# Embedding with indices spread by DMA and its layer norms inside the embedding loop, in a small language-model tower

**Profile.** The page is one execution under the profiler, slowest core; times in us unless marked ns, Lnnn a source line. Parts: engine busy times, 40 slices in busy tenths (PEclk is TensorE's granted clock), DMA queues, the critical chain, the costliest instruction groups (busy, mean ns, idle before and its releaser), DMA issues.

```text
span 231.0 us, 5040 instructions
## 1 busy us (share of the span) xinstructions
PE 206.6 (89%) x1786; PEld 106.4 (46%) x1786; DVE 164.4 (71%) x448; ACT 143.2 (62%) x262; POOL 81.8 (35%) x190
## 2 busy tenths in 40 slices
PE   7799989658897698999998979899799999999995
PEld 7545547535455264646464636342243242332324
DVE  5688799668875566696685494849849848965663
ACT  2578771264766268767677855677766876657660
POOL 5407055007441663637389818449200000000000
PEclk9999999599999979999999999999999999999999
DMA  1380000000000000000000000015457155345402
GB/s 18 93 133 3 1 3 3 0 0 3 0 3 0 4 0 3 0 3 1 3 0 3 6 0 3 0 42 206 130 168 211 40 162 147 103 136 147 134 0 45
DMA packets 14712, 11.29 MB, mean 49 GB/s; under 512 B 9294, under 2 KB 10586, under 8 KB 14682
## 3 DMA queue, kind: packets, MB, share of 16 engines
q1 hardware_dynamic: 14302, 10.94, 17.5%
q10 hardware_dynamic: 386, 0.04, 0.1%
HBM read 9.80 MB, written 1.18 MB: 48 GB/s over the span
## 4 chain that ended last, share of the span: by engine, by line
PE 59%; DVE 22%; ACT 7%; issue 7%; POOL 4%; ACTq 0%; DVEq 0%; POOLq 0%
PE bank L1484 8%; PE bank L1379 7%; PE bank L1343 6%; PE bank L1331 4%; PE bank L1275 4%; DVE gy L882 4%; PE bank L1317 3%; PE bank L1351 3%; PE bank L1294 3%; PE bank L1208 3%; PE bank L1493 2%; PE bank L1230 2%; PE bank L1217 2%; PE bank L1177 2%; PE bank L1266 2%
## 5 line engine op out<-in xcount | busy, mean ns | idle before, releaser
L1141 ACT ACTIVATE hid<-bank,b_f,down 128x512 f32<-128x512 f32 x64 | 46.6, 772 | 18.9 <-PE bank L1379 18.9
L1484 PE MATMUL bank<-hid,w 128*64 128x512 f32 x128 | 34.5, 617 | 0.2 <-ACT hid L1141 0.2
L882 DVE SCALAR_TENSOR_TENSOR gy<-bank,b_f,gateb 128x512 f32<-128x512 f32 x32 | 23.7, 747 | 15.3 <-PE bank L1484 15.3
L719 DVE TENSOR_TENSOR ql<-bank,qh 128x512 f16<-128x512 f32 x32 | 21.8, 688 | 15.9 <-ACT qh L1032 15.9
L681 DVE TENSOR_TENSOR om<-bank,causal 128x512 f32<-128x512 f32 x32 | 20.5, 683 | 6.1 <-PE bank L1294 6.0
L1038 ACT ACTIVATE aT<-bank,down 128x512 f32<-128x512 f32 x32 | 20.2, 684 | 7.0 <-PE bank L1331 7.0
L1379 PE MATMUL bank<-xT,w_hi 128*128 128x512 f16 x64 | 24.5, 383 | 0.0
L1379 PE MATMUL bank<-xT,w_lo 128*128 128x512 f16 x64 | 24.3, 379 | 0.0
L1032 ACT ACTIVATE qh<-bank 128x512 f16<-128x512 f32 x32 | 19.0, 597 | 8.5 <-PE bank L1275 8.5
L1294 PE MATMUL bank<-qh,sTm 64*64 64x256 f16 x128 | 13.5, 273 | 7.5 <-DVE ql L719 2.9
L1331 PE MATMUL bank<-om,s 64*64 64x256 f32 x256 | 17.5, 389 | 0.0
(11 more groups left out here) (232 smaller groups left out, 460.6 us busy)
## 6 DMA issues: line engine op xcount, KB each, us to landing
gateb<-gate_d SPq DMA_DIRECT2D x64, 128.0 KB, 3.0
out_dram<-res SPq DMA_DIRECT2D x8, 128.0 KB, 1.9
w_raw<-in_L_ffn_W_dram SPq DMA_DIRECT2D x2, 256.0 KB
q_raw<-in_L_attn_Q_dram SPq DMA_DIRECT2D x2, 128.0 KB, 3.8
w<-in_L_ffn_W_dram SPq DMA_DIRECT2D x1, 256.0 KB
e_raw<-in_L_attn_E_dram SPq DMA_DIRECT2D x1, 128.0 KB
gate_d<-gT SPq DMA_DIRECT2D x4, 32.0 KB, 1.8
hid<-in_itok_BS_dram SPq DMA_DIRECT2D x5, 16.0 KB
```

Source lines behind the costliest of these rows:

```text
L719: dve.tensor_tensor(ql[:, u, n, :], q_bank(g, n)[:, :], qh[:, u, n, :], ALU.subtract).then_inc(q_used, 1)
L882: dve.scalar_tensor_tensor(out=gy[:, u, k, :], in0=bank[3 + k][:, :], scalar=b2_f[:, k:k + 1], in1=gateb[:, u, k, :], op0=ALU.add, op1=ALU ...
L1141: act.activation(hid[:, e, :], bank[e % 2][:, :], ACT.Gelu, bias=b1_f[:, e:e + 1], scale=down[:, 1:2]).then_inc(hid_ready, 1)
L1484: mm = pe.matmul(bank[3 + k][o:o + D, :], w2[:, 2 * k + par, :], hid[:, 2 * k + par, :], start=True, stop=True)
```

**Timings so far.**

- Time, median of 3: 233.97 us (233.76 to 236.84)
- Profiled execution: 232.75 us, its span 231.0 us
- Mean granted TensorE clock: 0.978 of full
- PE busy: 206.6 us, 89%
- VectorE (DVE) busy: 164.4 us, 71%
- ScalarE (ACT) busy: 143.2 us, 62%
- GpSimd (POOL) busy: 81.8 us, 35%
- Chain that ended last: PE 59%, DVE 22%, ACT 7%, issue 7%, POOL 4%

**Computes.**

```python
# N = 32 * 128 = 4096 tokens, D = 64
combined = concat([E_et[x], E_fc[i1], E_sc[i2], E_of[i3], E_tt[i4], E_rc[i5]], axis=-1)   # 6 x 16 wide
w_q = clip(round(W / (mean(|W|) + 1e-8)), -1, 1) * mean(|W|)        # ternary weights
h = layer_norm(combined @ w_q.T + b) * gamma + beta                 # first layer norm
s = layernorm(h)                                                    # second: no scale, no shift
h = h + attn(s, Q, E)       # r = sum over heads of ((s Q_h) s^T * tril) (s E_h^T), no softmax
x = layernorm(layernorm(h)) # third; the second of the two is the expert block's own, with its gamma, beta
h = h + top2_experts(x)     # 8 experts, gelu, gates by softmax of the top 2 logits
```

**Patch.** The indices go to the core as a 96x256 tile, GpSimd casts them to bf16, and they are written to a DRAM buffer; from there DMAs with a broadcast read write them to the 64 or 128 partitions that compare with them, in four blocks of groups, while the indices of group 0 are spread straight from the input. The matmuls that spread indices, ScalarE's copies and the selection matrix are gone. One comparison makes two chunks of a one-hot. Mean and variance of the three norms are finished with bn_aggr on VectorE; GpSimd no longer computes those of the second. GpSimd applies both norms of groups 0 and 1 too, which begins inside the embedding loop, where groups 0 to 3 get their statistics of the first norm; groups 4 to 7 get them during attention. The folding of biases on TensorE stands inside the attention of group 0, and the load of w2 has a semaphore of its own.

```diff
...
+    CHUNK = [0, 3, 1, 2]
+    TOKENS = [[(2, 0), (3, 1)], [(0, 0), (1, 0), (4, 1), (5, 1)]]
+    BLOCK = [(0, 1), (1, 3), (3, 5), (5, 7), (7, 8)]
+    block_of = [0, 1, 1, 2, 2, 3, 3, 4]
...
+            for n, a in enumerate(idx):
+                sp.dma_start(idx_i[16 * n:16 * n + 16, :], a.rearrange("(a b) s -> a (b s)", a=16)).then_inc(s_idx, 16)
             sp.wait_ge(emb_zero, 1)
             for n in range(3, 6):
                 load_table(sp, n)
-            for n, a in enumerate(idx):
-                sp.dma_start(idx_i[n:n + 1, :], a.rearrange("(a b) s -> a (b s)", a=1)).then_inc(s_idx, 16)
+            sp.wait_ge(idx_ready, 1)
+            sp.dma_start(idx_d.rearrange("n (a x) -> (n a) x", a=16), idx_h[:, :]).then_inc(s_idx_d, 16)
+            sp.wait_ge(s_idx_d, 16)
+
+            def spread_tokens(b):
+                x = slice(BLOCK[b][0] * GC, BLOCK[b][1] * GC)
+                for k in range(2):
+                    for n, j in TOKENS[k]:
+                        r, rows = place[n][1], tables[n].shape[0]
+                        sp.dma_start(token[k][r:r + rows, j, x],
+                                     idx_d[n:n + 1, x].broadcast_to([rows, x.stop - x.start])).then_inc(s_token[k][b], 16)
+
+            sp.wait_ge(token_zero, 1)
+            spread_tokens(1)
             sp.dma_start(q_raw[0:D, :, :], Q.rearrange("h i j -> i h j")).then_inc(s_q, 16)
             sp.dma_start(q_raw[D:P, :, :], Q.rearrange("h i j -> i h j")).then_inc(s_q, 16)
+            spread_tokens(2)
             sp.dma_start(gam[:, :], gamma.rearrange("(a n) -> a n", a=1).broadcast_to([P, D])).then_inc(s_gam, 16)
             sp.dma_start(bet[:, :], beta.rearrange("(a n) -> a n", a=1).broadcast_to([P, D])).then_inc(s_gam, 16)
+            spread_tokens(3)
+            spread_tokens(4)
...
+            pool.memset(token[1][64:P, 1, :].bitcast(I32), 0).then_inc(token_zero, 1)
+            pool.wait_ge(s_idx, 96)
+            pool.wait_ge(token_zero, 1)
+            pool.tensor_copy(idx_h[:, :], idx_i[:, :]).then_inc(idx_ready, 1)
...
-            convert(1)
...
-            def h_variance(g):
...
+                pool.wait_ge(h2_var, y)
                 lc.settle()
-                step(pool.tensor_tensor(m, f(1), f(4), ALU.add))
-                step(pool.tensor_tensor(d, f(1), f(4), ALU.subtract))
-                step(pool.tensor_tensor(v, f(2), f(5), ALU.add))
-                step(pool.tensor_scalar(m, m, 0.5, None, ALU.mult))
-                step(pool.tensor_tensor(d, d, d, ALU.mult))
-                step(pool.tensor_scalar(d, d, 0.25, None, ALU.mult))
-                step(pool.tensor_scalar(v, v, 1.0 / D, None, ALU.mult))
-                step(pool.tensor_tensor(v, v, d, ALU.add))
...
-            pool.wait_ge(ln1_ready, 1)
+            embed_norm(0)
             embed_norm(1)
+            normal(0)
+            keep(0, 0)
             embed_norm(2)
-            h_variance(2)
-
-
-            pool.memset(minus_half[:, :], -0.5).then_inc(pool_ln3, 1)
+            normal(1)
             for g in range(NG - 1):
-                if g >= 1:
-                    keep(g + 1, (g + 1) % 2)
+                keep(g + 1, (g + 1) % 2)
                 if g + 2 < NG:
                     normal(g + 2)
-                if g == 1:
-                    pool.wait_ge(ln1_ready, 2)
                 if g + 3 < NG:
                     embed_norm(g + 3)
-                    h_variance(g + 3)
...
+            def one_hot(g, u, k):
+                j = 2 - 2 * k
+                dve.wait_ge(s_token[k][block_of[g]], 16 * len(TOKENS[k]))
+                src = first_token[:, j:j + 2, :] if g == 0 else token[k][:, :, g * GC:(g + 1) * GC]
+                dve.tensor_scalar(hot[:, u, j:j + 2, :], src, row_id[:, 1 - k:2 - k],
+                                  None, ALU.is_equal).then_inc(hot_ready, 1)
+
+            one_hot(0, 0, 0)
+            dve.wait_ge(tab_hi, 1)
             product = bank[6][:, 0:NC * D].rearrange("p (c d) -> p c d", d=D)
-            link(dve.tensor_copy(tab[:, :, 0, :], product))
             dve.tensor_tensor(tab_f[:, :, :], product, tab[:, :, 0, :], ALU.subtract).then_inc(z_read, 1)
-            dve.wait_ge(z_read, 1)
-            link(dve.tensor_copy(tab[:, :, 1, :], tab_f[:, :, :]))
-            dve.tensor_tensor(tab[:, :, 2, :], tab_f[:, :, :], tab[:, :, 1, :], ALU.subtract).then_inc(tab_ready, 1)
-
-
-            def one_hot(g, u):
-                for c in range(NC):
-                    if c == 0:
-                        dve.wait_ge(spread, g * NC + 1)
-                        src = bank[0][:, :]
-                    else:
-                        dve.wait_ge(copied, g * 3 + c)
-                        src = idx_c[:, u, c, :]
-                    dve.tensor_scalar(hot[:, u, c, :], src, row_id[:, c:c + 1], None, ALU.is_equal).then_inc(hot_ready, 1)
+            one_hot(0, 0, 1)
...
+                dve.wait_ge(z_stats, (g + 1) * TG)
+                for t in range(TG):
+                    tt = bass.ds(g * TG + t, 1)
+                    dve.bn_aggr(row(mv1[:, tt, :]), row(stats[:, tt, :])).then_inc(z_var, 1)
+
+            def z_deviation(g):
+
+                dve.wait_ge(z_sd, g + 1)
+                dve.reciprocal(rstd1[:, tiles(g)], sd1[:, tiles(g)]).then_inc(ln1_ready, 1)
...
-            def moments(stats, mean, a, b):
...
+                dve.wait_ge(h_stats, (g + 1) * TG)
+                for t in range(TG):
+                    tt = bass.ds(g * TG + t, 1)
+                    dve.bn_aggr(row(mv2[:, tt, :]), row(hstats[:, tt, :])).then_inc(h_var, 1)
...
-            def first_normal(g):
...
-            dve.wait_ge(s_wgt, N_WGT)
-            dve.tensor_copy(beta_row[:, :], fb[0:D, 0:1].broadcast_to([D, P])).then_inc(beta_ready, 1)
-            dve.wait_ge(zt_done, NG - 3)
-            one_hot(NG - 2, 0)
...
+            next_hots(1)
+            next_hots(2)
+            dve.wait_ge(s_q, 32)
+            dve.tensor_reduce(peak[:, 0:1], q_raw[:, :, :], AX.XY, ALU.max,
+                              apply_absolute_value=True).then_inc(s_peak, 1)
+            z_moments(0)
+            next_hots(3)
             dve.wait_ge(s_amax, 1)
             scales(0, 1)
-            embed_scalars(0, NA, 1, 1)
-            dve.wait_ge(zt_done, NG - 2)
-            one_hot(NG - 1, 1)
+            z_deviation(0)
+            z_moments(1)
+            next_hots(4)
+            z_deviation(1)
             dve.wait_ge(q_hi_ready, 1)
             dve.scalar_tensor_tensor(out=q_lo[:, :], in0=q_raw[:, :, :].rearrange("p h j -> p (h j)"),
                                      scalar=up[:, 0:1], in1=q_hi[:, :], op0=ALU.mult,
                                      op1=ALU.subtract).then_inc(q_ready, 1)
-            dve.wait_ge(s_gam, 32)
-            z0, h0 = z[:, 0:TG, :], h[:, 0:TG, :]
-            ch.done(dve.tensor_tensor(z0, z0, over(mean1, 0, TG), ALU.subtract))
-            ch.settle()
-            ch.done(dve.tensor_tensor(z0, z0, over(rstd1, 0, TG), ALU.mult))
-            ch.settle()
-            ch.done(dve.tensor_tensor(z0, z0, gam[:, :].unsqueeze(1).broadcast_to([P, TG, D]), ALU.mult))
-            ch.settle()
-            ch.done(dve.tensor_tensor(h0, z0, bet[:, :].unsqueeze(1).broadcast_to([P, TG, D]), ALU.add))
-            ch.settle()
+            z_moments(2)
+            next_hots(5)
+            z_deviation(2)
             h_moments(0)
+            z_moments(3)
+            next_hots(6)
+            deviation(0)
+            z_deviation(3)
             h_moments(1)
-            dve.wait_ge(h_stats, 2 * TG)
-            moments(hstats, mean, 0, 2 * TG)
-            add_eps(0, 2 * TG)
-            z_moments(NG - 4)
-            dve.wait_ge(batch_sd, 2)
-            ch.done(dve.reciprocal(rstd[:, 0:2 * TG], tmp2[:, 0:2 * TG]))
-            ch.settle()
-            first_normal(0)
-            dve.wait_ge(s_pool, 3)
-            first_normal(1)
+            next_hots(7)
+            s_lower(0)
+            deviation(1)
+            h_moments(2)
+            s_lower(1)
...
+                dve.wait_ge(h2_stats, (g + 1) * TG)
+                for t in range(TG):
+                    tt = bass.ds(g * TG + t, 1)
+                    dve.bn_aggr(row(mv3[:, tt, :]), row(stats[:, tt, :])).then_inc(h2_var, 1)
...
+                if 0 < g and g + 3 < NG:
+                    z_deviation(g + 3)
...
-                if first:
-                    z_moments(NG - 3)
-                    z_moments(NG - 2)
-                if g == 1:
-                    dve.wait_ge(z_stats, NT)
-                    moments(stats, mean1, NA, NT)
-                    add_eps(NA, NT)
+                if left >= 4:
+                    z_moments(g + 4)
...
+            dve.wait_ge(s_wgt, N_WGT)
+            dve.tensor_copy(beta_row[:, :], fb[0:D, 0:1].broadcast_to([D, P])).then_inc(beta_ready, 1)
             for n in range(HP):
                 q_lower(0, 0, n)
             m_lower(0, 0)
-            h_moments(2)
             attend(0, 0, first=True)
...
```

(127 more changed lines are left out.)

263 lines of the change are left out of this document (69 added, 194 removed).

**Forecast.** VectorE was taken to bound the embedding loop: 37.5 us against 43.02 wins 5.5, late norms another 1.5, the folding pays for itself, experts unchanged; sum 7 us, 234.0 to 227.0 us, range 221.0 to 232.5.

**Effect.** The edit cost 4.5% of the run time.

The changed kernel took 245.02 us (median of 4, 244.77 to 245.93) against 234.13 us before (median of 4), a ratio of 1.0446 with a 95% interval of 1.0363 to 1.0529: slower, where 227.0 us and faster was forecast. Its profiled execution took 245.19 us, its span 243.5 us.

A forecast was written before the change was run, and what follows sets the result against it.

The forecast's parts named there:

- two chunks of a one-hot: Embedding loop: two chunks at once, 128x1024, priced at 0.7 us, below twice the 421 ns of one chunk.
- VectorE's 9 us of lone norms: In front of the first turn: VectorE does both norms of groups 0 and 1 alone; they move between groups.
- the late norms: Attention: norms of groups 4 to 7 no longer hold up groups 1 and 2, another 1.5 us won.
- four statistics and four aggregations: Embedding loop on VectorE: six sets of moments at 0.15 us an operation, 7.2 us in all.
- the experts: Expert part of the kernel: claimed to stay as it is.
- so what bounds the loop is VectorE: Embedding loop: with the norms moved, VectorE's work sets the time to s_lower(0), 37.5 us against 43.02, 5.5 us won.
- all its waits: Embedding loop: VectorE's waits up to the lower half of s of group 0, put at 2 us.
- It can't start group 1 before ... 14 us: Embedding loop: VectorE starts group 1 at 14 us, after indices are converted, written to DRAM and spread.
- The 3.0 us taken from the spread of the gates: Index DMAs: a like spread of 128 KB lands in 3.0 us; three transfers in line support the start time.
- fold_beta ... some 3 us ..., but the wait for GpSimd's variance ... goes, which I take to pay for it: Group 0's attention: folding biases adds some 3 us, paid for by losing the wait for group 2's variance at 52.29.
- The rival named in the forecast: No gain, 236 us: index traffic delays weights, VectorE's bn_aggr and one-hots cost twice the price; within 2% 0.22, slower 0.08.

**Why the prediction was wrong.**

**The outcome.** The kernel became 11 us slower (245.0 against 234.1 us, ratio 1.0446, interval 1.0363 to 1.0529), where 7 us faster was forecast. The main cause is one that the forecast didn't have: group 0's first layer norm moved to GpSimd, behind an idle stretch that follows GpSimd's partition_all_reduce (the maximum of Q over the partitions). That stretch is taken here for a load of code. In the kernel before it took 7.0 us of otherwise idle time; in the changed one it lies on the path and takes 11.4 us. With the all_reduce replaced by a copy both the stretch and its wait are gone, and the kernel took 238.65 us, 6.4 us less. Of the edits made to the changed kernel itself, only those that removed or shortened this stretch won time.

The folding of biases inside the first attention and statistics put in front of an addition that TensorE waits for come next. Each was moved in the kernel without the load, and won 5.0 and 2.8 us; both together left 230.4 us (ratio 0.9767). By the ratios against the kernel before on the same chip the three weigh 5.1, 7.1 and 3.7 us, and the last two together 10.8; so load and folding are of one size, and which is the larger isn't settled. That the stretch belongs to the all_reduce is shown; that it is a load of code is a reading of it.

**What was right.** VectorE's 9 us of lone norms in front of the first turn (TensorE's step that opens attention) did go (both norms of group 0 and the second of group 1; the forecast says both of groups 0 and 1), and so did the wait for the late norms: the stretch from group 1's first mask on VectorE to group 2's fell from 15.7 to 12.1 us, 3.6 us where 1.5 was forecast. Operations were priced high rather than low: two chunks of a one-hot 0.57 us (0.7 forecast), four statistics and four aggregations 1.0 us a set (1.2 forecast). The part behind the first mask of group 7, mostly the experts, grew by 1.0 us only.

**The step that failed first: "so what bounds the loop is VectorE".** The sum put VectorE's start at 14 us, its work up to the lower half of s of group 0 (s_lower) at 21.5 us and all its waits at 2 us, so 37.5 us. In the changed kernel VectorE began at 16.5 us, worked for 14.9 us and stood idle for 13.7 us, which gives the 45.0 us at which s_lower(0) ran. So the work was priced too high and the waits nearly seven times too low. The largest waits were 4.0 us for h from GpSimd, 2.7 for z, 2.7 for the upper half of s, and 2.6 for the indices. The wait for h is the one that the stretch behind the all_reduce makes.

The turn then came at 47.9 us, and TensorE set the last part of that. After 4.2 us idle in front of the last two groups' table look-ups its granted clock was 0.50 from 38 to 46 us, and those look-ups took 8.7 us; in the kernel without the load they took 5.1 us at 1.00. Over 10 to 48 us the granted clock was 0.69, against 0.95 in the kernel before (10 to 43 us). What the lower clock costs by itself in the loop was not separated from the idle time that goes with it.

The stretch was in the trace before, if one had asked what GpSimd did between its instructions: 6.7 us idle in front of the all_reduce and 7.0 us in front of a later iota, both with "issue" as the reason. The second cost nothing there, since the first norm then waited another 2.4 us for VectorE anyway.

**"It can't start group 1 before ... 14 us".** The term was mis-sized. The write of the indices to DRAM landed only after 4.8 us, the six spreads of the first block took 0.4 to 0.6 us each to issue, and the last of them landed after 6.4 us: the second half of group 1's one-hot came at 19.5 us. The 3.0 us taken from the spread of the gates are those of transfers beside less traffic (DMA engines 39% busy against 91%). With all index DMAs left out (the one-hots reading zeros) the kernel took 237.0 us, 8 us less (9 by the ratios); part of that is the load, which then took 6.8 us.

**Why moving the load or the folding alone won nothing.** With an iota taking the load in front of the waits for gamma and the deviation, the kernel took 245.8 us: the load didn't wait for them, it ran for 11.6 us from the end of the all_reduce. The theory that it is paid only behind those waits fell with this run. With blocks 2 to 4 of the indices left out and the rest as late as ever, the load took 7.0 us and the kernel 241.7 us, so it is the spreading of the later blocks that stretches it. With the folding back in front of the first turn the kernel took 245.1 us: groups 0 and 1 came 6.8 us closer, and group 0 came 5.2 us later.

**"fold_beta ... some 3 us ..., but the wait for GpSimd's variance ... goes, which I take to pay for it".** It did not pay: the stretch from group 0's first mask to group 1's grew from 10.3 to 17.0 us. The folding of the biases took 5.5 us, not 3, since TensorE's granted clock was 0.50, half of full (1.2 of 2.4 GHz), from 54 us on, after 2.1 us idle in front of the turn of group 1; and TensorE holds the attention of group 0 up for all of it. Moved into that idle time, in the kernel without the load, its sixteen small matmuls took 1.9 instead of 3.5 us, groups 0 and 1 were 10.3 us apart, and the kernel took 233.6 us instead of 238.65.

**What the forecast left out.** The statistics of the first norm for groups 4 to 7 stand on VectorE ahead of the addition that brings attention's result back. They take 1.0 us a group, and the periods of groups 2 and 3 grew by 1.2 and 1.5 us. Behind the other statistics, without the load, they gave 235.9 us instead of 238.65. That VectorE is busy only 64% of the time didn't help: its order was on the path there.

**The rival named in the forecast**, 236 us by late weights and VectorE's prices, was the wrong one: the weights had landed long before VectorE came to ask for them (no wait), and the prices were below the forecast's, not twice it.

**What to carry to other kernels.**

When work moves to an engine, look at that engine's idle time in the profile before, not only at its busy time: an idle stretch with "issue" as its reason costs nothing while nobody waits, and comes due when work is put behind it. Price a DMA by transfers that ran beside as much traffic as it will meet, and count the DMAs that others will have to share with it. A block of small work moved from an idle stretch into a busy one pays twice, by its place and by the clock that the idle stretch has taken down; try each such move alone only once nothing else holds the same stretch.

**What the runs showed of the hardware.**

GpSimd idles in front of a partition_all_reduce and once more behind it. The stretch behind it didn't follow at once in the kernel before: casts, memsets and affine_selects ran first, and it came in front of an iota. With a copy in the place of the all_reduce neither stretch was there. This is what the DMAs did meanwhile:

| stretch | us | GB/s | DMA engines busy |
|---|---|---|---|
| behind, kernel before (22 to 29 us) | 7.0 | 2 | 1% |
| behind, no index DMAs (17.4 to 24.2 us) | 6.8 | 4 | 1% |
| behind, one block of indices (22.0 to 28.9 us) | 7.0 | 68 | 37% |
| behind, changed kernel (22.3 to 33.7 us) | 11.4 | 155 | 81% |
| in front, kernel before (10.1 to 16.7 us) | 6.7 | 142 | 88% |

The last row forbids the simple answer: there the weights came in with the DMA engines busier than in the changed kernel, and the stretch kept its length. So it isn't any traffic that lengthens it. The packets of that row were small (3170 for 0.95 MB from 10 to 17 us, against 2080 for 1.90 MB from 22 to 34 us in the changed kernel); whether the larger packets, the broadcast reads or the other of the two stretches make the difference is open. The Trainium skill, GPSIMD Engine Reference, section Instruction dispatch, says that such code is loaded by DMA at run time and that the first call after it costs about 6 us with no instruction in the profile to show for it; the traces agree that no instruction shows it and read 6.3 to 7.0 us where it isn't stretched. That it can grow by two thirds beside index DMAs stands only in these runs. The Trainium skill, DMA: Bandwidth & Descriptors, section Queues, rings and completion order, has each DMA engine take turns between queues a whole packet at a time, by which a load would wait for the packets of others; no run here shows the load's own packets.

Copying 48 KB of indices from 96 partitions to DRAM took 4.8 us to land while ScalarE's queue was spreading group 0's indices.
